# Order of loads in the projection, and of the weights' split in the last two turns of an attention kernel

**Profile.** How to read it: one execution, slowest core, us unless ns; L and a number is a source line. 1 busy time by engine, 2 the same in 40 slices (tenths; PEclk the granted TensorE clock), 3 DMA queues, 4 the chain that set the end, 5 groups by cost and what they waited for, 6 DMA issues and landing times.

```text
span 1924.5 us, 42506 instructions
## 1 busy us (share of the span) xinstructions
PE 1782.6 (93%) x14144; PEld 1358.1 (71%) x14144; DVE 1458.9 (76%) x4482; ACT 1168.2 (61%) x2746; POOL 819.9 (43%) x863
## 2 busy tenths in 40 slices
PE   6668999999996999999998999779999999899998
PEld 5553544444444888888877888668888888788888
DVE  5337999999973889888996555378888888855653
ACT  3223888888873777777775333357777777733332
POOL 1001333333343545555553444345555555355544
PEclk9875999999986999999998999989999999999999
DMA  5662223332312011011103221120111011132231
GB/s 167 225 222 87 66 57 79 79 77 67 73 34 91 29 35 32 28 34 34 34 29 124 66 66 55 33 70 28 32 34 35 29 31 32 42 124 77 89 99 33
DMA packets 121072, 128.89 MB, mean 67 GB/s; under 512 B 13605, under 2 KB 104505, under 8 KB 120649
## 3 DMA queue, kind: packets, MB, share of 16 engines
q1 hardware_dynamic: 120904, 126.77, 22.3%
HBM read 84.17 MB, written 42.49 MB: 66 GB/s over the span
## 4 chain that ended last, share of the span: by engine, by line
PE 42%; DVE 15%; POOL 8%; issue 2%; ACT 2%; DMA 0%; DVEq 0%; SPq 0%; POOLq 0%; ACTq 0%
PE l_ps_k L413 8%; PE l_ps_s L1472 6%; PE l_ps_h L413 5%; PE l_ps_q L413 4%; PE l_ps_o L413 4%; PE l_ps_s L1364 3%; PE l_ps_s L1353 3%; PE l_ps_o L1376 3%; DVE plain L1731 3%; DVE plain L1785 2%; DVE plain L1721 2%; POOL plain L1122 2%; POOL plain L1127 2%; DVE plain L1707 2%; PE l_ps_s L1334 2%
## 5 line engine op out<-in xcount | busy, mean ns | idle before, releaser
L826 ACT ACTIVATE prob<-ps_t 128x512 f32<-128x512 f32 x576 | 313.2, 598 | 74.8 <-PE ps_t L750 70.0
L1120 POOL TENSOR_TENSOR plain<-plain 128x512 f32<-128x512 f32 x128 | 164.7, 1286 | 390.8 <-DVE plain L1707 381.4
L1552 ACT ACTIVATE plain<-plain 128x256 f32<-128x256 f32 x512 | 253.6, 498 | 73.2 <-DVE plain L1721 72.8
L887 DVE CUSTOM_DVE_ANT_0 ps_s<-ps_s,causal 128x512 f32<-128x512 f32 (+3 forms) x512 | 234.9, 521 | 9.1 <-PE ps_s L711 6.1
L413 PE MATMUL l_ps_k<-split_s,rounded 128*128 128x512 f32 x768 | 217.5, 419 | 11.5 <-DVE rounded L1679 11.3
L606 POOL TENSOR_SCALAR_AFFINE_SELECT prob<-prob 128x256 f32<-128x256 f32 x256 | 103.1, 421 | 290.6 <-ACT prob L826 290.6
L776 PE MATMUL ps_o<-prob,vs 128*32 128x256 f32 (+1 forms) x2816 | 195.6, 369 | 3.5 <-POOL prob L606 2.4
L413 PEld LDWEIGHTS l_ps_k<-split_s,rounded 128*128 128x128 f32 x768 | 136.7, 191 | 61.9 <-issue 19.2
L893 DVE TENSOR_REDUCE minus_far<-ps_s 128x1 f32<-128x512 f32 x256 | 161.9, 683 | 23.2 <-PE ps_s L711 20.0
L1731 DVE TENSOR_SCALAR plain<-plain 128x256 f32<-128x256 f32 x512 | 157.8, 350 | 9.1
L750 PE MATMUL ps_t<-qs,ks 50*128 50x512 f32 (+3 forms) x768 | 152.0, 434 | 4.0 <-ACT prob L826 3.5
(11 more groups left out here) (155 smaller groups left out, 3754.5 us busy)
## 6 DMA issues: line engine op xcount, KB each, us to landing
q_parts<-shared SPq DMA_DIRECT2D x32, 256.0 KB
k_parts<-shared SPq DMA_DIRECT2D x32, 256.0 KB
qs<-q_parts SPq DMA_DIRECT2D x64, 128.0 KB, 2.8
ks<-k_parts SPq DMA_DIRECT2D x64, 128.0 KB, 2.9
plain<-layer_in SPq DMA_DIRECT2D x128, 64.0 KB, 2.0
plain<-layer_in SPq DMA_DIRECT2D x64, 128.0 KB, 2.2
layer_mid<-plain SPq DMA_DIRECT2D x64, 128.0 KB, 1.7
plain<-layer_mid SPq DMA_DIRECT2D x32, 256.0 KB, 5.2
```

The costliest lines, as they stand in the source:

```text
L826: act.activation(buffer_of(j, n)[:, h], ps_t[:, bank_of("tile", n, h)], ACT.Exp).then_inc(p_ready, 1)
L887: ins = dve.tensor_tensor_reduce(made, made, causal[:, CHUNK - n:CHUNK], -1.0, -NEG, ALU.add, ALU.min, minus_max[half][:, h, t:t + 1])
L1120: pool.tensor_tensor(side(unit, s), straight[:, s], crossed[:, s], ALU.add).then_inc(added, 1)
L1552: ins = act.activation(prob[p][:, h2, :], prob[p][:, h2, :], ACT.Exp, bias=minus_max[:, h:h + 1], scale=-1.0, accum_out=row_sum[:, h:h + 1])
```

**Starting point.**

| what | value |
|---|---|
| median of 3 runs | 1918.02 us |
| the profiled execution's own time | 1926.33 us |
| its span in the profile | 1924.5 us |
| `project`: first to last matmul | about 17 to 126 us |
| `attend`: first to last work | 138 to 592.4 us |
| `local_layers`: first DMA to the end | 598 to 1924.5 us |
| TensorE busy, 60 to 80 us, and granted clock | 11.22 of 20 us, 0.76 |
| VectorE busy, 200 to 500 us | 293.8 of 300 us |
| two exponentials of one tile on ScalarE | 1.08 us |

**Task.**

```python
def reference(query, key, value, in_proj, out_proj, ffn...):     # query: (4, 1024, 256) f32
    x = query
    xn = layernorm(x)
    return x + attn(xn, ...) + ffn(xn, ...)

def attn(query, in_proj_weight, out_proj_weight):                # 16 heads of 16, causal
    q, k, v = split(query @ in_proj_weight.T)
    scores = where(causal, q @ k.T / 4, -inf)
    return (softmax(scores) @ v) @ out_proj_weight.T

def ffn(x, ...):                                                 # two layers, in all of which:
    x = x + local_attention(rotary(l2norm(shift(x) @ wqkv))) @ wo    # 8 heads of 64, window 128
    x = x + (a * gelu(g)) @ w2 + b2                              # a, g = split(layernorm(shift(x)) @ w1 + b1)
```

**Modification.** In `project`, the load of chunk c + 3's x is issued behind the store of chunk c + 1's normalised rows and ahead of the stores of chunk c's q and k parts; before, the load of chunk c + 2 was issued behind all the stores of chunk c - 1. The rows of ones are loaded one chunk later. Pairs 0 and 1 are loaded in chunks 4 and 5 instead of 2 and 3, and pairs 2 and 3 at the start of `attend`, instead of chunks 4 and 5. In the last turn of `attend` the weights' split is cut into five parts, four of which wait until GpSimd has finished a given mask.

```diff
-            for i in range(B - 1):
-                for j in range(2):
-                    store_xn(i, j)
-                    load_x(i + 1, j)
-                    store_qk(i, j)
...
-                    if i >= 1:
-                        for a in range(2):
-                            sp.wait_ge(qk_stored[a], 8 * 16)
-                        n = 2 * (i - 1) + j
-                        load_pair(sp, qs[n], ks[n], q_parts, k_parts, n, loaded[n])
-            for j in range(2):
-                store_xn(B - 1, j)
-                store_qk(B - 1, j)
+            store_xn(0, 0)
+            load_x(1, 0)
+            for c in range(CHUNKS):
+                if c + 1 < CHUNKS:
+                    store_xn((c + 1) // 2, (c + 1) % 2)
+                if c + 3 < CHUNKS:
+                    load_x((c + 3) // 2, (c + 3) % 2)
+                store_qk(c // 2, c % 2)
+                if c == 2:
+                    set_ones()
+                if c in (4, 5):
+                    for a in range(2):
+                        sp.wait_ge(qk_stored[a], 8 * 16)
+                    load_pair(sp, qs[c - 4], ks[c - 4], q_parts, k_parts, c - 4, loaded[c - 4])
...
+            for j in range(2, RING):
+                load(0, j)
             maximum_rows(0, 0)
...
+            def split_high(n, dst, *where):
+                dve.tensor_copy(dst[:, HI], raw_weights(*where)).then_inc(weights_hi, 1)
+
+            def split_low(n, dst, *where):
                 dve.wait_ge(weights_hi, n + 1)
-                dve.tensor_tensor(dst[:, LO], raw, dst[:, HI], ALU.subtract).then_inc(weights_split, 1)
+                dve.tensor_tensor(dst[:, LO], raw_weights(*where), dst[:, HI], ALU.subtract).then_inc(weights_split, 1)
+
+            def masks_done(j, n):
+                dve.wait_ge(masked, 5 * number(TURNS - 1, j) + n)
...
-            for j in range(RING - 2):
+            for j in range(RING - 1):
                 step(TURNS - 1, j)
             dve.wait_ge(weights_in, 3 * 16)
-            split_weights(0, wqkv_s, 0, KE, 3 * INNER)
-            step(TURNS - 1, RING - 2)
-            split_weights(1, wo_s, KE * 3 * INNER, PAIRS, E)
+            masks_done(RING - 2, 3)
+            split_high(*QKV)
+            split_high(*OUT)
+            masks_done(RING - 1, 1)
+            split_low(*OUT)
+            step(TURNS - 1, RING - 1)
+            masks_done(RING - 1, 3)
+            split_low(*QKV)
+            masks_done(RING - 1, 5)
             scale_rotary()
-            step(TURNS - 1, RING - 1)
             invert_sums(TURNS - 1, RING - 1)
```

More of the change, by code:

```diff
@@ L230, in store_qk, with set_ones @@
                                      qk[j][:, part, m, :].bitcast(F32)).then_inc(qk_stored[j], 16)
+            def set_ones():
+                sp.wait_ge(rows_made, CONSTANTS)
+                for n in range(RING):
+                    for h in range(2):
+                        sp.dma_start(ks[n][64 * h + ROWS:64 * h + ROWS + 2, :].bitcast(F32), ones[:]).then_inc(ones_in, 16)
             for j in range(2):
                 load_x(0, j)
-            for i in range(B - 1):
-                for j in range(2):
-                    store_xn(i, j)
-                    load_x(i + 1, j)
-                    store_qk(i, j)
[L239 to L243, removed]
-                    if i >= 1:
-                        for a in range(2):
-                            sp.wait_ge(qk_stored[a], 8 * 16)
-                        n = 2 * (i - 1) + j
-                        load_pair(sp, qs[n], ks[n], q_parts, k_parts, n, loaded[n])
-            for j in range(2):
-                store_xn(B - 1, j)
-                store_qk(B - 1, j)
+            store_xn(0, 0)
[12 more added lines that the diff above has]
+                    load_pair(sp, qs[c - 4], ks[c - 4], q_parts, k_parts, c - 4, loaded[c - 4])
             sp.wait_ge(zero_rows, 32)
@@ L924, in _, with raw_weights @@
                     step(i, j)
-            def split_weights(n, dst, at, k, cols):
-                raw = w_raw[:, at:at + k * cols].rearrange("p (k n) -> p k n", k=k)
-                dve.tensor_copy(dst[:, HI], raw).then_inc(weights_hi, 1)
+            QKV, OUT = (0, wqkv_s, 0, KE, 3 * INNER), (1, wo_s, KE * 3 * INNER, PAIRS, E)
+            def raw_weights(at, k, cols):
+                return w_raw[:, at:at + k * cols].rearrange("p (k n) -> p k n", k=k)
+            def split_high(n, dst, *where):
+                dve.tensor_copy(dst[:, HI], raw_weights(*where)).then_inc(weights_hi, 1)
+            def split_low(n, dst, *where):
                 dve.wait_ge(weights_hi, n + 1)
-                dve.tensor_tensor(dst[:, LO], raw, dst[:, HI], ALU.subtract).then_inc(weights_split, 1)
+                dve.tensor_tensor(dst[:, LO], raw_weights(*where), dst[:, HI], ALU.subtract).then_inc(weights_split, 1)
+            def masks_done(j, n):
+                dve.wait_ge(masked, 5 * number(TURNS - 1, j) + n)
             def scale_rotary():
```

**Effect.** Change in run time: -0.6%.

The changed kernel takes 1907.26 us (median of 20 runs, 1895.92 to 1929.44), the kernel before 1920.09 us beside it (20 runs). The ratio is 0.994, 95% interval 0.9921 to 0.9959: 0.6% of 1920 us, or 11.5 us.

The account below looks back on a forecast made before the run. The projection was taken as bound by x's arrival, its end by the stores; 12 us (projection) + 2 (tail waits) + 4 (tail clock) = 18 us, from 1918 to 1900 us, range 1886 to 1913.

Parts of the forecast that it names:

- The waits for x: Projection: VectorE waits 35.8 us in all for x, loaded behind the stores; nearly all of these waits should go.
- The projection's gain: Projection: 12 us of the 35.8 us of waits for x counted as gained, since the stores stay.
- run into the stores' drain sooner: Projection's end: the last four stores, 256 KB each, take 7.44 us to issue; a faster projection meets this drain sooner.
- The two pairs moved out: Projection's queues: moving two pairs' loads (1.5 MB) behind the stage takes some 6 us out, costing nothing in attention's first pass.
- 2 us of waits: Attention's tail: splitting the weights between GpSimd's masks removes about 2 us of waits.
- 6.5 us of clock at six chances in ten: Attention's tail: if the clock holds, some 13 tiles gain about 0.5 us each, 6.5 us; counted as 4 us.
- The way to the other side: Projection and attention: projection ends at 138 us as before, maxima delayed, clock falls anyway: 1923 us; slower by over 0.5% 0.04.
- a first round trip of the maxima delayed by the moved pairs: Attention's start, in the slower case: the two moved pairs delay the first maxima's round trip by 6 us.

**Why the sum came out smaller than predicted.**

The measured gain is 11.5 us (ratio 0.994, 0.9921 to 0.9959), and it has two causes, of about equal size as far as the runs can tell. The weights' split between the masks, put into the kernel before by itself, gave 5.6 us (0.9971, 0.9945 to 0.9996): attention's tail, from VectorE's last row of maxima to GpSimd's last product, took 27.9 us instead of 35.7. The loads' new order by itself gave 4.8 us (0.9975, 0.9947 to 1.0004), which its interval does not quite part from nothing. Together that is 10.4 us, close to the whole, each with some 5 us to either side. The prediction was 18 us, 1900 us.

**The waits for x.** The prediction said that x arrives late behind the stores, 35.8 us of waiting in all, and that nearly all of that goes. It did: no wait for x is left in the changed kernel's profile.

**The projection's gain, which the prediction put at 12 of those 35.8 us.** This is the term that was mis-sized: it measured 4.8 us. The prediction had said that a faster projection would run into the stores' drain sooner; it ran into the stores in each of the last four of the eight chunks. ScalarE now waits 43.8 us there for the stores of two chunks earlier, where it had waited 0.9 us, so most of what x gave back is waited for there. TensorE ends the projection 12 us sooner (114.3 instead of 126.2 us), and then stands idle for 17.4 instead of 11.9 us. In two profiles with the old loads attention started at 138.2 and 136.8 us, in three with the new ones at 131.7, 132.4 and 136.2: 4.0 us sooner in the mean. In the last of these the drain ran at 174 to 194 GB/s, in the other two at about 203, and in the kernel before at 162 to 200.

The single runs say more when each is set against its mean granted clock. This is an estimate: one line through all kernels' runs, 1.5 us for each 0.001 of the clock. At equal clock the kernel with the loads' new order alone took 3.3 us less than the kernel before, the whole change 3.3 us less, only x loaded ahead 2.9 less, only the pairs loaded later 0.6 less, and the new split alone 1.2 us more, each to within 1.2 to 1.4 us. So the loads' gain does part from nothing, what can be told of it lies with x, and the split's gain comes with the clock. The mean clock also counts the projection, where the loads' order shifts it too, so the sizes are rough.

**The two pairs moved out, for which the prediction took 6 us of transfers out of the queues.** As a count of bytes this was wrong. With x ahead alone and all pairs still loaded in the projection attention started at 131.6 us, and with all four pairs moved out the last store was still issued at 132.8 us. What drains is the parts' stores; they keep the 16 DMA engines busy for 0.53 of their time, at 203 GB/s, and loads fit beside them. Moving pairs 2 and 3 cost attention nothing that its trace shows; moving pairs 0 and 1 as well made TensorE wait for them, and attention started at 146.7 us.

**The tail, 2 us of waits and 6.5 us of clock at six chances in ten.** This held: 6 us forecast, 5.6 us measured by the split alone. In the two profiles where the clock stayed up the tail was some 7.7 us shorter, where its waits and clock together make 8.5 us. With the old split VectorE's subtraction of 3.4 us ran beside masks that need 0.41 us each, two of them took 2.97 us, and TensorE waited 1.44 us; the clock fell to half in all four profiles with the old split. With the new split it stayed at full speed in two of three, and in the third it fell late, for a tail of 30.7 us, although TensorE's waits up to the fall had been the same as in one of the two. Putting only the long subtraction back made one mask last 2.57 us, TensorE wait 1.53 us and the clock fall, for a tail of 32.8 us, though timed runs lost only 1.5 us of the gain by it, which their intervals do not part from nothing. The Trainium skill says of this pair of engines (SBUF — State Buffer, "Who interferes with whom") that a VectorE instruction with two inputs in SBUF and a GpSimd instruction that reads SBUF exclude each other, whichever comes first, for the whole instruction; the trace agrees, since the mask that took 2.57 us ended 0.3 us after the subtraction. The copy with one input did the same in the kernel before: beside its 1.76 us a mask lasted 1.80 us and ended 0.3 us after it.

**The way to the other side.** Full queues, a first round trip of the maxima delayed by the moved pairs, and a clock that falls anyway would have made 1923 us. The queues' store side is indeed full, but only half of the engines' time goes to it, and the tail's clock mostly held. No delay of the maxima shows: the time from attention's start to VectorE's last row of maxima follows the moment of the clock's rise within 0.6 us in all eight profiles, wherever the pairs are loaded.

**What the two profiles alone would have said.** Their spans differ by 25.2 us, twice the measured gain. 10.0 us of that lie in attention's first part and are chance: the clock rose 31.8 us after attention's start in one and 57.3 us in the other. A kernel with the same instructions up to attention's tail as the changed one had it rise after 66.1 us.

What stays open: with only x moved ahead attention started 6.5 us sooner, with only the pairs moved 9.7 us, each in one profile, while the ratios showed no gain (0.9994, 0.9968 to 1.002, and 1.0001, 0.9973 to 1.003). The chance of the clock hides part of that; how much of the pairs' earlier start is real, no run here settles. Nor does any show why the clock fell in one tail and not in another with the same waits.

**What to carry to other kernels.**

A load that comes late because it sits behind stores is worth moving ahead, but only as much is gained as the stores leave: look at who waits for the stores' buffers, and at the DMA share while nothing but the stores is in flight. A long VectorE instruction, here a subtraction with two inputs and also a copy with one, should not start just before a short GpSimd instruction that TensorE waits for (masks of 0.41 us lasted 1.80 to 2.57 us beside them); behind a wait for that instruction the subtraction cost nothing that the trace shows. And before a stretch is credited to a change, look at the granted clock in it in several profiles: two single profiles here made a gain of 11.5 us look like 25.

**What the runs showed of the hardware.**

The granted clock rose from half to full at very different moments: 31.8 to 66.1 us after attention's start in eight profiles, and 31.8, 52.3 and 66.1 us in the three whose kernels have the same instructions up to attention's tail. TensorE was busy for 4.37 to 5.00 us of the 5 us slice ahead of the one with the rise, and in the kernel before for all of 170 to 195 us, at half clock. Each microsecond at half clock costs 0.39 us there, so by an estimate from these numbers two executions of one kernel can differ by some 13 us. The clock shows in the times: over the 19 runs of the changed kernel that the ratio uses, time and mean granted clock move together with a correlation of -0.97, 1.6 us for each 0.001 of the clock; in which stretch the clock of those runs differed, they do not show. The Trainium skill says (TensorE: Matmul & The Clock Gate, Part 1) that how much of a kernel runs at the low clock varies from run to run with a phase that the kernel does not set; that it varies, the traces show, and the phase itself none of them does.
